# A graph kernel's sorting front: edge attributes loaded in two gapless parts, places computed in pieces, part of the scatter moved into the rank stage, ranks and list products taken in turn chunk by chunk

### What does this kernel compute?

```python
h = jnp.maximum(_layernorm(x, axis=-1), 0.0)
# first convolution (dst is sorted, src is not)
msg = h[src] + edge_attr_64
agg_mean = segment_sum(msg, dst, N) / maximum(deg, 1.0)[:, None]
g = (1.0 + eps[0]) * h + agg_mean
g = relu(batchnorm(g @ W1 + b1, gamma1, beta1))
x = x + relu(batchnorm(g @ W2 + b2, gamma2, beta2))
# second part
h = jnp.maximum(_layernorm(x, axis=-1), 0.0); xs = [h]
for l in range(3):
    m1 = (h @ lin1_w[l].T)[src]; out1 = seg_mean(m1, dst, n)
    m2 = (h @ lin2_w[l].T)[dst]; out2 = seg_mean(m2, src, n)
    h = relu(h @ root_w[l].T + root_b[l] + out1 + out2); xs.append(h)
out = x + concatenate(xs, axis=-1) @ final_w.T + final_b
```

### What does the change do?

The attributes are loaded as whole rows of 112, 15 and 1 partitions into a gapless buffer, and four ScalarE copies spread them to the 68-wide rows. The places are computed in five pieces inside the rank loop, and GpSimd scatters 28 of the 49 groups (a group is now the four chunks ranked together) in the rank stage, the other 21 in normalise_input. The parameters' loads are issued in the rank stage, and only their turning keeps a block of its own. The rank loops are unrolled. In the edge stage one chunk's rank products stand between about three list products, where a group's four chunks stood between one or two steps of eight.

```diff
+    def ends(self, dve, done):
         nc, so, d = self.nc, self.so, self.d
-        ch = Chain(dve, self.order)
-        dve.wait_ge(self.ranked, C)
         pay = so.attr[:, :, D:W_ROW] if d == 0 else so.pay
-        nc.vector.tensor_copy(pay[:, :, 0], so.key[:, 1 - d, :])
-        nc.vector.tensor_copy(pay[:, :, 1], so.key[:, d, :])
-        nc.vector.memset(pay[:, :, 2:4], 0.0)
-        ch.link(nc.vector.tensor_copy(self.whole[:, :], so.rank[:, :]))
-        nc.vector.tensor_scalar(self.part[:, 0, :], self.whole[:, :], 127, None, ALU.bitwise_and)
-        ch.link(nc.vector.tensor_scalar(self.part[:, 1, :], self.whole[:, :], 7, None, ALU.logical_shift_right))
-        ch.link(nc.vector.tensor_copy(self.part_f[:, :, :], self.part[:, :, :]))
-        ch.link(nc.vector.scalar_tensor_tensor(out=self.part_f[:, 1, :], in0=self.part_f[:, 0, :], scalar=float(C), in1=self.part_f[:, 1, :], op0=ALU.mult, op1=ALU.add))
-        nc.vector.tensor_copy(so.spot[:, :], self.part_f[:, 1, :])
+        nc.vector.tensor_copy(pay[:, :, 0], so.key[:, 1 - d, :]).then_inc(done, 1)
+        nc.vector.tensor_copy(pay[:, :, 1], so.key[:, d, :]).then_inc(done, 1)
+        nc.vector.memset(pay[:, :, 2:4], 0.0).then_inc(done, 1)
+
+    def spots(self, dve, a, b, done):
+
+        so, eng = self.so, self.nc.vector
+        of = lambda x: x.rearrange("p (h c) -> p h c", h=2)[:, :, 2 * a:2 * b]
+        whole, low, high = of(self.whole[:, :]), self.part[:, 0, :], self.part[:, 1, :]
+        ch = self.spotting
+        dve.wait_ge(self.ranked, B * b)
+        ch.link(eng.tensor_copy(whole, of(so.rank[:, :])))
+        eng.tensor_scalar(of(low), whole, 127, None, ALU.bitwise_and)
+        ch.link(eng.tensor_scalar(of(high), whole, 7, None, ALU.logical_shift_right))
+        eng.tensor_copy(of(self.part_f[:, 0, :]), of(low))
+        ch.link(eng.tensor_copy(of(self.part_f[:, 1, :]), of(high)))
+        ch.link(eng.scalar_tensor_tensor(out=of(self.part_f[:, 1, :]), in0=of(self.part_f[:, 0, :]), scalar=float(C), in1=of(self.part_f[:, 1, :]), op0=ALU.mult, op1=ALU.add))
+        eng.tensor_copy(of(so.spot[:, :]), of(self.part_f[:, 1, :])).then_inc(done, 1)
...
-    def scatter(self, pool):
-        for g in range(CG):
-            s = g % 4
-            if g >= 4:
-                pool.wait_ge(self.scattered[s], (g // 4) * 16 * B)
-            for c in range(B * g, B * g + B):
-                self.nc.gpsimd.indirect_dma_start(out=self.so.tables[self.d], out_offset=bass.IndirectOffsetOnAxis(ap=self.so.spot[:, c:c + 1], axis=0), in_=self.rows[:, c, :], in_offset=None).then_inc(self.scattered[s], 16)
+        self.scattered = scattered
+
+    def scatter(self, pool, g):
+        s = g % 4
+        if g >= 4:
+            pool.wait_ge(self.scattered[s], (g // 4) * 16 * B)
+        for c in [chunk(g, i) for i in range(B)]:
+            self.nc.gpsimd.indirect_dma_start(out=self.so.tables[self.d], out_offset=bass.IndirectOffsetOnAxis(ap=self.so.spot[:, c:c + 1], axis=0), in_=self.rows[:, c, :], in_offset=None).then_inc(self.scattered[s], 16)
...
+SPOTTED = (8, 16, 24, 32, CG)
+EARLY = 28
...
-                sp.dma_start(so.attr[0:127, :, 0:D], edge_attr[0:127 * C, :].rearrange("(p c) d -> p c d", c=C)).then_inc(attr_here, 16)
-                sp.dma_start(so.attr[127:128, 0:E - 127 * C, 0:D], edge_attr[127 * C:E, :].rearrange("(p c) d -> p c d", p=1)).then_inc(attr_here, 16)
-                sp.wait_ge(attr_here, 32)
+                edge_attr = a["edge_attr_64"]
+                for lo, hi in ((0, 112), (112, 127)):
+                    sp.dma_start(raw[lo:hi, :], edge_attr[lo * C:hi * C, :].rearrange("(p c) d -> p (c d)", c=C)).then_inc(attr_here, 16)
+                sp.dma_start(raw[127:128, 0:(E - 127 * C) * D], edge_attr[127 * C:E, :].rearrange("(p c) d -> p (c d)", p=1)).then_inc(attr_here, 16)
+                load_parameters(nc, k, so, a, sp)
+            @block.scalar
+            def _(act):
+                act.wait_ge(attr_here, 48)
+                for i in range(B):
+                    c = slice(i * CG, (i + 1) * CG)
+                    nc.scalar.copy(so.attr[:, c, 0:D], tiles(raw[:, :])[:, c, :]).then_inc(attr_spread, 1)
 
...
-                nc.gpsimd.memset(so.attr[:, :, 0:D], 0.0).then_inc(attr_cleared, 1)
+                pool.wait_ge(attr_spread, B)
+                pool.wait_ge(ends_there, 3)
+                for g in range(EARLY):
+                    pool.wait_ge(spotted, sum(p <= g for p in SPOTTED) + 1)
+                    sc.scatter(pool, g)
...
-                def group(g, s):
-                    back(rk.one_hot, dve, g, s, 0, CG)
-                    back(rk.read, dve, g, s, 1, CG)
-                by_group(dve, group, 1, CG)
-                rk.spots(dve)
+                rk.ends(dve, ends_there)
+                for g in range(CG + 1):
+                    if g < CG:
+                        rk.one_hot(dve, g, g % 4)
+                    if g >= 1:
+                        rk.read(dve, g - 1, (g - 1) % 4)
+                    if g in SPOTTED:
+                        rk.spots(dve, [0, *SPOTTED][SPOTTED.index(g)], g, spotted)
 
             @block.tensor
             def _(t):
                 by_group(t, lambda g, s: ct.add(t, g, s), n=CG)
                 ct.add_lanes(t)
                 rk.begin(t)
-                by_group(t, lambda g, s: rk.prefix(t, g, s), n=CG)
+                for g in range(CG):
+                    rk.prefix(t, g, g % 4)
...
-                sc.scatter(pool)
+                for g in range(EARLY, CG):
+                    sc.scatter(pool, g)
+                sc.all_there(pool)
...
-    def add(self, t, d, n, msg, list_of):
+    def add(self, t, d, n, msg, list_of, some=range(8)):
 
         hot = d * HOTS + n
-        if n % (STEP // 8) == 0:
-            i = n // (STEP // 8)
-            why = "places and chunks are clamped where the list is made"
-            words = 2 * STEP + 2 * (i % 2 == 0)
-            _, self.at = self.nc.values_load_multi_w_load_instructions(list_of[0:1, WORDS * i:WORDS * i + words], engines=[t.engine], min_val=0, max_val=msg.shape[1], skip_runtime_bounds_check_because=why)
-            if i % 2 == 0:
-                t.wait_ge(self.arrived, self.at[2 * STEP] & 127)
-                t.wait_ge(self.free, self.at[2 * STEP + 1] & 127)
-        t.wait_ge(self.hot, hot + 1)
-        for q in range(8):
+        if some[0] == 0:
+            if n % (STEP // 8) == 0:
+                i = n // (STEP // 8)
+                why = "places and chunks are clamped where the list is made"
+                words = 2 * STEP + 2 * (i % 2 == 0)
+                _, self.at = self.nc.values_load_multi_w_load_instructions(list_of[0:1, WORDS * i:WORDS * i + words], engines=[t.engine], min_val=0, max_val=msg.shape[1], skip_runtime_bounds_check_because=why)
+                if i % 2 == 0:
+                    t.wait_ge(self.arrived, self.at[2 * STEP] & 127)
+                    t.wait_ge(self.free, self.at[2 * STEP + 1] & 127)
+            t.wait_ge(self.hot, hot + 1)
+        for q in some:
...
-        ranks_at = [n * HOTS // CG for n in range(CG)]
+        upto = [c * 8 * HOTS // C for c in range(C + 1)]
+        steps_at = [[(n, range(max(a - 8 * n, 0), min(b - 8 * n, 8))) for n in range(a // 8, (b + 7) // 8)] for a, b in zip(upto, upto[1:])]
...
-                for n in range(HOTS):
-                    for r in range(CG):
-                        if ranks_at[r] == n:
-                            rk.prefix(t, r, r % 4)
-                    pr.add(t, 0, n, rows_of, so.first_list)
+                for c in range(C):
+                    rk.prefix(t, c // 4, c // 4 % 4, [c % 4])
+                    for n, some in steps_at[c]:
+                        pr.add(t, 0, n, rows_of, so.first_list, some)
 
             @block.vector
             def _(dve):
@@ -821,15 +885,15 @@
                 rk.second_start(dve)
                 pr.match(dve, 0, 0)
                 rk.one_hot(dve, 0, 0)
-                for n in range(HOTS):
-                    if n + 1 < HOTS:
-                        pr.match(dve, 0, n + 1)
-                    for r in range(CG):
-                        if ranks_at[r] == n:
-                            if r + 1 < CG:
-                                rk.one_hot(dve, r + 1, (r + 1) % 4)
-                            rk.read(dve, r, r % 4)
-                rk.spots(dve)
+                for c in range(C):
+                    if c + 4 < C:
+                        rk.one_hot(dve, (c + 4) // 4, (c + 4) // 4 % 4, [c % 4])
+                    for n, some in steps_at[c]:
+                        if some[0] == 0 and n + 1 < HOTS:
+                            pr.match(dve, 0, n + 1)
+                    rk.read(dve, c // 4, c // 4 % 4, [c % 4])
+                rk.ends(dve, spotted)
+                rk.spots(dve, 0, CG, spotted)
...
-def load_parameters(nc, k, a):
+                for g in range(CG):
+                    sc.scatter(pool, g)
+                sc.all_there(pool)
+
+
```

(105 more changed lines are left out.)

### What does the profiler show before the change?

The page is one execution under the profiler, slowest core; times in us unless marked ns, Lnnn a source line. Parts: engine busy times, 40 slices in busy tenths (PEclk is TensorE's granted clock), DMA queues, the critical chain, the costliest instruction groups (busy, mean ns, idle before and its releaser), DMA issues. The chain is left out here.

```text
span 3793.0 us, 56822 instructions
## 1 busy us (share of the span) xinstructions
PE 3050.7 (80%) x14641; PEld 2272.2 (60%) x14641; DVE 2354.4 (62%) x4934; ACT 1173.2 (31%) x3754; POOL 1833.9 (48%) x1771
## 2 busy tenths in 40 slices
PE   6660332688888998978839999998999997999988
PEld 1120000355554443346629889887989886988987
DVE  9880996555553334678834664873564685466476
ACT  0000220122222223447714444332444332444433
POOL 1000775688800000047737777606777732777760
PEclk9775555566565558978855995995896798599598
DMA  0000444222204443569922972852693574298275
GB/s 18 19 19 20 132 141 145 28 46 46 49 32 141 140 132 98 139 187 321 322 80 66 302 256 71 268 214 85 200 305 120 180 254 177 57 302 273 66 214 161
DMA packets 318026, 552.41 MB, mean 146 GB/s; under 512 B 89149, under 2 KB 89467, under 8 KB 317675
## 3 DMA queue, kind: packets, MB, share of 16 engines
q1 hardware_dynamic: 228203, 471.37, 37.7%
q0 software_dynamic: 78400, 52.30, 7.4%
q10 hardware_dynamic: 11200, 25.91, 2.6%
HBM read 267.80 MB, written 281.55 MB: 145 GB/s over the span
## 5 line engine op out<-in xcount | busy, mean ns | idle before, releaser
L778 POOL DMA_INDIRECT layer_msg<-m_tab,kept_other x1176 | 1119.9, 952 | 653.8 <-issue 308.6
L753 PE MATMUL layer_ps_ring<-layer_msg,layer_oh 128*128 x7140 | 1116.1, 329 | 104.6 <-issue 52.0
L753 PEld LDWEIGHTS layer_ps_ring<-layer_msg,layer_oh 128*128 128x128 f32 x7140 | 1095.5, 244 | 163.5 <-issue 158.9
L731 DVE TENSOR_TENSOR layer_oh<-layer_ps_lanes,kept_match 128x1024 f32<-128x1024 f32 x450 | 550.2, 1224 | 673.1 <-PE layer_ps_ring L753 672.4
L763 ACT ACTIVATE layer_mean<-layer_ps_ring,kept_inv 128x64 f32<-128x64 f32 x2400 | 523.3, 329 | 1165.8 <-PE layer_ps_ring L753 1161.4
L337 POOL DMA_INDIRECT sorted<-early_pay,early_spot x196 | 204.9, 1045 | 663.1 <-POOLq L93 603.6
L337 POOL DMA_INDIRECT sorted<-attr_attr,early_spot x196 | 193.4, 987 | 430.5 <-POOLq L93 371.1
L778 POOL DMA_INDIRECT msg_own<-h_tab,early_other x196 | 304.3, 1552 | 105.9 <-issue 58.9
L753 PE MATMUL edges_ps_ring<-msg_own,edges_oh 128*128 x1190 | 234.2, 382 | 83.2 <-DVE edges_oh L731 34.6
L753 PEld LDWEIGHTS edges_ps_ring<-msg_own,edges_oh 128*128 128x128 f32 x1190 | 223.9, 291 | 101.8 <-issue 101.8
L763 ACT ACTIVATE edges_mean<-edges_ps_ring,kept_inv 128x64 f32<-128x64 f32 x400 | 87.2, 329 | 428.9 <-PE edges_ps_ring L753 428.9
(11 more groups left out here) (252 smaller groups left out, 4126.6 us busy)
## 6 DMA issues: line engine op xcount, KB each, us to landing
layer_y<-y_tab SPq DMA_DIRECT2D x200, 256.0 KB, 4.6
m_tab<-layer_m SPq DMA_DIRECT2D x100, 512.0 KB
layer_turned_in<-t_tab SPq DMA_DIRECT2D x150, 256.0 KB, 4.4
y_tab<-layer_y SPq DMA_DIRECT2D x150, 256.0 KB, 3.0
z_tab<-layer_mean SPq DMA_DIRECT2D x150, 256.0 KB, 3.8
layer_z<-z_tab SPq DMA_DIRECT2D x150, 256.0 KB
m_tab<-fin_m SPq DMA_DIRECT2D x50, 512.0 KB, 4.0
t_tab<-layer_rows_t SPq DMA_DIRECT2D x100, 256.0 KB, 2.9
```

Source lines behind the costliest of these rows:

```text
L731: self.nc.vector.tensor_tensor(self.oh[:, at % 3], self.lanes[:, 0:P].unsqueeze(1).to_broadcast([P, 8, P]), self.k.match[:, d, 8 * n:8 * n ...
L753: add = self.nc.tensor.matmul(self.ring[:, bass.ds(place, D)], self.oh[:, hot % 3, q, :], msg[:, bass.ds(chunk, D)], start=False, stop=Tru ...
L778: self.nc.gpsimd.indirect_dma_start(out=to(q), out_offset=None, in_=table, in_offset=bass.IndirectOffsetOnAxis(ap=index(q), axis=0), **({" ...
```

### How long did it take before?

| | before |
|---|---|
| median, us | 3794.57 |
| profiled execution, us | 3794.96 |
| its span, us | 3793.0 |
| granted TensorE clock, mean | 0.74 |
| PE busy | 3050.7 us, 80% |
| DVE busy | 2354.4 us, 62% |
| ACT busy | 1173.2 us, 31% |
| POOL busy | 1833.9 us, 48% |

### What was expected?

It took GpSimd's scatters to bound the first stage, VectorE normalisation, and fetches (363 us and a tail) and TensorE's busy time (381 us) the edge stage. Savings 52 + 23 + 65 = 140 us gave 3655 us, 8 in 10 between 3610 and 3705.

### What happened to the run time?

Change in run time: -4.5%.

| | before | after |
|---|---|---|
| median, us | 3791.15 (4 runs) | 3620.73 (4 runs) |
| ratio | | 0.9554, 95% interval 0.9521 to 0.9588 |
| span of the profiled execution, us | 3793.0 | 3617.7 |
| granted TensorE clock, mean | 0.74 | 0.742 |

The kernel became 4.5% faster. The spans differ by 175.3 us, and the traces say stage by stage where they went. A stage's start is read from the first VectorE instruction of its block.

What follows compares the result with a forecast made beforehand.

Steps and rivals of the forecast that it cites:

- One engine of sixteen carries the load: First stage: the 6.2 MB attribute load at 19 GB/s, share 0.06, uses one DMA engine of sixteen, taking 342.70 us.
- Scatters from about 180 to 322 us end the first stage: First stage: GpSimd's 112 chunk scatters, 142 us, end it, not the ranks; normalisation starts near 331 instead of 383 us.
- the place steps in pieces, forecast at 8 us more: First stage: smaller place steps add some 8 us to the ranks' 286 us.
- the term of 52 us: First stage: saving from normalisation starting near 331 instead of 383 us, with load split and parameter loads under the ranks.
- the forecast sum of 140 us: Whole kernel: total saving claimed, 52 us first stage, 23 us normalisation and 65 us edge stage.
- the two other terms: Normalisation, some 23 us saved, and the edge stage, about 65 us saved.
- Normalisation then ends with VectorE, 23 us less: Normalisation stage: with 84 scatters left, 107 us, VectorE alone sets the end, about 236 us; some 23 us saved.
- The edge stage's waits are filled, 65 us less: Edge stage: chunk-by-chunk turns filled with list products remove about 65 of 101 us of TensorE idle time.
- forecast as the time of loading the list's words into registers: Edge stage: the rest of 101 us idle, after about 65 us go, is loading the list's words into registers.
- TensorE's busy time, 381 us, is a floor of that stage: Edge stage: cannot go below TensorE's busy time, 381 us; the other floor is the fetches, 363 us and a tail.
- A lower clock or more switches make it slower: Edge stage: four times the rank/list switches add issue time, lower clock eats the rest, near 3830 us; slower 0.02.

### Why the prediction held, and where its steps were off

The main cause of the measured 4.5% (3791.15 to 3620.73 us) is the attribute load's partition count. Before, issued for 127 partitions at once, the 6.2 MB went through one DMA engine of sixteen, at 19 GB/s and a DMA share of 0.06, until 355.6 us, 69 us after the last place (the row in HBM that an edge goes to) was known. Issued for 112 and 15 partitions and otherwise unchanged, the kernel before took 3721.8 us instead of 3789.85 us: 68 of the 170 us. The second cause, nearly as large, is the edge stage's order: with it alone put back, the kernel after took 3678.1 us, 57 us more. Without the early scatters alone it took 3638.3 us, 17.5 us more. The other 28 us no run takes apart; by the traces 16.2 us of them are the parameters' loads, which now run under the ranks.

- **One engine of sixteen carries the load: right, and shown from both sides.** Split with its gaps, the load moved at 180 GB/s (share 0.97). Gapless but in one part of 127 partitions, it had a share of 0.07, with 29 GB/s moved in its stretch, and the kernel took 3737.8 us. The Trainium skill's page "DMA: Bandwidth & Descriptors", in the section "Why a DMA increments its semaphore by 16 and not by 1", has the rule: the number of engines is the largest number up to 16 that divides the slowest dimension, with 127 partitions named as a case of one engine. The traces agree. By that rule 112 partitions give sixteen engines. The same page of the Trainium skill, in its section "Specifications", gives about 27 GiB/s, 29 GB/s, for one engine. The gapless load's some 27 GB/s come near it, and the 19 GB/s of the load with gaps lie a third below.
- **Scatters from about 180 to 322 us end the first stage: wrong.** This is the step that was mis-sized. The first places, forecast near 180 us, were there at 135 us, as the ranks begin near 105 us; they did so before, too (the first rank is read at 107.82 us), so this could have been read ahead. The 112 early scatters, each 1.28 us with its pause (143 us together, as forecast), ran from 136 to 279.5 us, and the ranks end the stage at 287 us: the place steps in pieces, forecast at 8 us more, moved the last place from 286.5 to 286.9 us. Normalisation starts at 296.3 us, not 331 us, and the term of 52 us measured 86.4 us. That is where the surplus over the forecast sum of 140 us lies: the two other terms, 88 us in the forecast, measured 87.7 us. The term divides into 70.1 us by which the parameters' block starts earlier (289.96 instead of 360.09 us) and 16.2 us by which it is shorter (22.6 us before, 6.4 us after).
- **Normalisation then ends with VectorE, 23 us less: right.** It became 25.5 us shorter. With no early scatter the stage took 26.8 us more, but the kernel only 17.5 us more, as the stage ahead was 5.2 us shorter without scatters beside the ranks (one-hots 318 instead of 338 ns), and the stages behind it, with the same code, took 6 us less.
- **The edge stage's waits are filled, 65 us less: right in mechanism, and in size partly by luck.** It became 62.2 us shorter, and with the old order put back it took 484.4 us, as before. TensorE's weight loads no longer wait for VectorE's reads (102 us before). The size rests on the floor of the next point, which was none. What stays idle, forecast as the time of loading the list's words into registers, is 32 us, of which 17.0 us are waits for gathered rows.
- **TensorE's busy time, 381 us, is a floor of that stage: wrong.** The busy time did stay (381 us before, 383 us after), but at a granted clock that fell from 0.60 to 0.51, so that most of the stage was TensorE's work at 1.2 GHz. In its timeline six pair products take 1.17 us from the first one's start to that of the product behind them, and a rank product 0.33 us; 1190 and 391 of them at that pace are an estimated 362 of 415 us. With one more product per chunk the clock was 0.87, TensorE busy 277 us with 12% more products, and the stage 34 us shorter. The Trainium skill's page "Trainium Kernel Development and Optimization", section "Performance Expectations", warns that matrix-product busy time is a bad measure of the distance to a limit, because the products are pipelined. The traces agree, a rank product being shown as 0.54 us long where the next starts 0.33 us behind it; that the stage could go below this "floor" with more work in it came from the clock. The Trainium skill's page "TensorE: Matmul & The Clock Gate", section "What's actually happening", says that the clock is held back by default and activity releases it. The run with the added products agrees; the change itself does not, as TensorE was busy 92% of the stage at a clock of 0.51 and before it 80% at 0.60. What about the order or the added products moves the clock, no run here separates.
- **A lower clock or more switches make it slower: did not come true as a loss**, though the clock did fall. The gaps filled were worth more than the clock lost.

### What carries over to other kernels?

Look at the DMA share of a long load before its bytes or its pieces: a share near one sixteenth is one engine, and splitting off the rows that spoil the partition count (112 and 15 for 127) brought the load from 343 to 43 us here for one line of code. A stage that seems to have an engine's busy time as its floor has it only at the clock of that stretch: read the granted clock of the stretch before and after, and where an order without gaps stands at 0.5, try what another order or added products do to it before taking the stage as done. When work is moved under another stage, the start that counts is when its first input is ready, and it must be read from the timeline.

### What did the runs show that was not expected?

- Adding 196 products of 128x400 f16 to a stage of 1591 products made the kernel 41 us faster (3620.7 to 3579.3 us): the granted clock of the stage went from 0.51 to 0.87.
- A stage in which TensorE was busy 92% of the time ran at a clock of 0.51, and the same products with gaps, busy 80%, at 0.60 (0.58 with the old order put back).
- One DMA engine moved some 27 GB/s in whole rows of 50 KB and 19 GB/s in 256-byte pieces landing with gaps. In two parts, the load with gaps moved 180 GB/s up to 40 us and 92 GB/s up to 55 us, 149 GB/s over all (12 to 55 us); without gaps it was 204 GB/s (8 to 42 us).
